# Combined side transfers, grouped Gram matmuls, a separate q norm and a later cast of the scan weights

**Profiler page.** One profiled execution on the slowest core, in us unless ns is written; L12 is line 12 of the kernel. 1 busy time (PEld: TensorE's weight loads), 2 busy tenths in 40 slices (PEclk: granted clock), 3 DMA queues, 4 the chain that ended last, 5 costly groups with the idle time before them and its releaser, 6 DMA issues.

```text
span 402.3 us, 13432 instructions; the slowest of 8 cores (400.4 to 402.3 us)
## 1 busy us (share of the span) xinstructions
PE 356.7 (89%) x5025; PEld 324.4 (81%) x5025; DVE 282.1 (70%) x1282; ACT 188.8 (47%) x560; POOL 199.7 (50%) x419
## 2 busy tenths in 40 slices
PE   3579997579999997488999998499999999999996
PEld 3579993578898885378798996299999999999995
DVE  4857755697875659734576757767777777777775
ACT  3768536766655555535675555384124451111110
POOL 6211210255777676053655556455555554556774
PEclk9999999599999999599999999669999987999999
DMA  5776660252222000062223100000000000000101
GB/s 141 218 161 144 129 205 2 45 134 63 64 56 68 18 2 2 0 151 58 59 54 68 30 0 2 3 5 4 3 5 3 4 4 5 6 3 5 33 23 33
DMA packets 15507, 20.25 MB, mean 50 GB/s; under 512 B 8873, under 2 KB 9929, under 8 KB 15410
## 3 DMA queue, kind: packets, MB, share of 16 engines
q1 hardware_dynamic: 13376, 14.20, 15.0%
q0 software_dynamic: 1696, 4.84, 4.9%
q10 hardware_dynamic: 370, 0.35, 0.5%
HBM read 7.00 MB, written 0.79 MB: 19 GB/s over the span
## 4 chain that ended last, share of the span: by engine, by line
PE 52%; DVE 15%; POOL 12%; issue 9%; DMA 7%; ACT 4%; SPq 1%; POOLq 0%; DVEq 0%
PE bank L828 13%; PE bank L923 10%; POOL below L678 9%; PE bank L945 5%; PE bank L757 5%; DMA taps<-xh 4%; PE bank L853 3%; PE bank L835 3%; PE bank L864 2%; DMA x_rows<-in_x 2%; PE bank L862 2%; PE bank L882 2%; PE bank L979 2%; PE bank L874 2%; PE bank L717 1%
## 5 line engine op out<-in xcount | busy, mean ns | idle before, releaser
L923 PE MATMUL bank<-fronts,w_part 112*128 112x32 bf16 x2274 | 116.5, 182 | 3.1 <-DVE fronts L1612 1.7
L678 POOL TENSOR_TENSOR below<-fronts 112x64 f32<-112x64 f32 (+1 forms) x256 | 74.8, 292 | 63.0 <-DVE fronts L1642 56.9
L923 PEld LDWEIGHTS bank<-fronts,w_part 112*128 112x128 bf16 x2274 | 91.2, 98 | 6.3 <-issue 1.7
L945 PE MATMUL bank<-fronts,w_part 112*128 112x64 bf16 (+1 forms) x1155 | 81.6, 199 | 0.0
L828 PE MATMUL bank<-w_conv,taps 128*128 128x288 f32 x504 | 77.3, 299 | 0.4 <-ACT v_ring L1147 0.2
L1642 DVE TENSOR_TENSOR fronts<-bank,below 112x32 f32<-112x32 f32 x508 | 75.9, 187 | 1.8 <-PE bank L923 0.6
L828 PEld LDWEIGHTS bank<-w_conv,taps 128*128 128x128 f32 x504 | 70.2, 188 | 2.0 <-ACT v_ring L1147 0.9
L945 PEld LDWEIGHTS bank<-fronts,w_part 112*128 112x128 bf16 x1155 | 59.0, 100 | 0.0
L585 POOL TENSOR_TENSOR qk_lo<-qk_now,qk_hi 128x384 fp32r<-128x384 f32 x30 | 31.4, 1050 | 40.6 <-ACT v_ring L1147 36.0
L1143 ACT CAST qk_hi<-bank 128x192 fp32r<-128x192 f32 x60 | 20.1, 335 | 34.6 <-PE bank L835 29.0
L979 PE MATMUL bank<-fronts,one_part 112*128 112x128 bf16 (+3 forms) x196 | 33.7, 229 | 0.3 <-DVE fronts L1642 0.3
(11 more groups left out here) (207 smaller groups left out, 669.0 us busy)
## 6 DMA issues: line engine op xcount, KB each, us to landing
taps<-xm SPq DMA_DIRECT2D x19, 160.0 KB, 2.6
taps<-xh SPq DMA_DIRECT2D x31, 80.0 KB, 2.7
taps<-xm SPq DMA_DIRECT2D x21, 63.0 KB, 3.0
taps_c<-taps SPq DMA_DIRECT2D x30, 40.0 KB, 2.0
taps_c<-taps SPq DMA_DIRECT2D x30, 36.0 KB, 2.0
raw<-in_raw_small SPq DMA_DIRECT2D x1, 720.0 KB, 5.6
raw<-in_taps SPq DMA_DIRECT2D x1, 720.0 KB, 8.2
raw<-in_raw_small POOLq DMA_DIRECT2D x1, 720.0 KB, 6.6
```

What stands on the lines that cost most here:

```text
L678: pool.tensor_tensor(below[0:SPAN, s % BELOWS, at:, :], fronts[0:SPAN, s % FRONTS, at:2, 1:1 + U], upper(s, at, 2 - at)[:, :, 1:1 + U], AL ...
L923: mm = pe.matmul(out, w_part[part][0:SPAN, 3 * way + du, :], front[:, :, du:du + U], start=first and du == 0, stop=last and du == 2, skip_ ...
L945: pe.matmul(rest_out(m, part, len(piece)), w_part[order][0:SPAN, 3 * way_to(m - LAG * part) + du, :], front[:, :, du:du + U], start=order ...
```

**Timings so far.**

| | us |
|---|---|
| median of 3 runs | 403.8 |
| the profiled execution, its own time | 404.21 |
| its span on the slowest core | 402.3 |
| PE busy | 356.7 (89%) |
| DVE busy | 282.1 (70%) |
| POOL busy | 199.7 (50%) |
| ACT busy | 188.8 (47%) |

**Computes.**

```python
def _L0_conv_ref(x, w_qkv, w_dw, w_proj):
    qkv = conv1x1(x, w_qkv); qkv = depthwise3x3(qkv, w_dw)
    q, k, v = split(qkv, 3)                 # 48 channels each, 8 heads of 6
    q, k = _l2norm(q), _l2norm(k)           # over the 4096 pixels
    attn = softmax(einsum('bhdn,bhen->bhde', q, k) * 6 ** -0.5)
    return conv1x1(einsum('bhde,bhen->bhdn', attn, v), w_proj)

def _L1_conv_ref(x, ...):                   # _L2_conv_ref is the same
    qkv = depthwise3x3(conv1x1(x, w_hidden) + b_hidden, w_dw) + b_dw
    q, k, v = split(qkv, 3)                 # 96 channels each
    out = irfft2(rfft2(q patches 8x8) * rfft2(k patches 8x8))
    return conv1x1(v * layernorm_over_channels(out), w_out) + b_out

def _L3_conv_ref(x, ...):                   # down, up, right, left
    nxt = row + conv1d(carry, w, b)         # one step per row or column

x = x + _L0(_gn(x)); x = x + _L1(_gn(x)); x = x + _L2(_gn(x)); x = x + _L3(_gn(x))
```

**Change tried.** There are four parts.

- In phases 1 and 2 the two outer column shifts of the moved rows (`dx` 0 and 2) are written by one transfer for each `dy` in place of two, so four transfers a slab and not six. The order of the partitions in `taps_c`, and of the weights that go with it, changes to suit.
- The Gram matmul computes columns of k alone (48 in place of 112), for four blocks together after the last block of a slab, from a ring of eight blocks in place of four.
- The squared norm of q, which was the diagonal of the Gram matrix, is now summed by GpSimd from the folded blocks, two blocks at a time, and reduced over the partitions by four matmuls of one column. GpSimd's loads of constants are issued between these steps.
- ScalarE loads the square-root table ahead of the mixing, and casts the scan weights behind the weight rounding of phase 1 in place of ahead of the norm.

```diff
-        qk0 = put("qk0", 4, 2 * HALF)
+        qk0 = put("qk0", QK_RING, 2 * HALF)          # QK_RING = 8
+        q_square, q_total = put("q_square", 2, 2, C), put("q_total", 2, C)
...
-        def move_rows(eng, phase, o, dx):
+        def move_middle(eng, phase, o):
...
-            src = xm[h + WHOLE:h + C, e] if o and dx == 1 else taps[WHOLE:C, k, dx]
+            src = xm[h + WHOLE:h + C, e] if o else taps[WHOLE:C, k, 1]
             for dy in range(2):
-                at = PART * (3 * dy + dx)
+                at = 3 * PART * dy
                 eng.dma_start(taps_c[at:at + PART, k, 0:STAGED - dy, :].bitcast(F32), src[:, dy:, :].bitcast(F32)).then_inc(done, 16)
+
+        def move_sides(eng, phase, o):
+
+            k = o % SLOTS
+            done = second_rows if o == 1 else c_ready[k]
+            for dy in range(2):
+                at = 3 * PART * dy + PART
+                dst = taps_c[at:at + 2 * PART, k, 0:STAGED - dy, :]
+                eng.dma_start(dst.bitcast(F32), taps[WHOLE:C, k, 0:3:2, dy:, :].bitcast(F32)).then_inc(done, 16)
...
-                move_rows(pool, l + 1, 1, 1)
+                move_middle(pool, l + 1, 1)
                 pool.wait_ge(staged, (l + 1) * SLABS + 2)
-                move_rows(pool, l + 1, 1, 0)
-                move_rows(pool, l + 1, 1, 2)
+                move_sides(pool, l + 1, 1)
...
+            def square_pair(j):
+
+                pool.wait_ge(att_evac, 2 * j + 2)
+                q = qk0[:, 2 * j % QK_RING:2 * j % QK_RING + 2, 0:C]
+                if j == 0:
+                    pool.tensor_tensor(q_total[:, :, :], q, q, ALU.mult).then_inc(q_squared, 1)
+                    return
+                pool.tensor_tensor(q_square[:, j % 2], q, q, ALU.mult).then_inc(q_squared, 1)
+                pool.wait_ge(q_squared, j + 1)
+                wait(pool, q_added, j - 1)
+                pool.tensor_tensor(q_total[:, :, :], q_total[:, :, :], q_square[:, j % 2], ALU.add).then_inc(q_added, 1)
...
+            gated = {1: ATT_LOADS, 4: LOADS[0:1], 6: LOADS[1:2], 8: LOADS[2:3], 10: LOADS[3:]}
+            for j in range(SUMMED_PAIRS):            # 15
+                square_pair(j)
+                for dst, src in gated.get(j, []):
+                    pool.dma_start(dst, src).then_inc(att_loaded if j == 1 else loaded, 16)
...
+            for b in range(2 * SUMMED_PAIRS, SLABS * BLOCKS):
+                square_last(b)
...
             def products(b):
                 pe.wait_ge(att_evac, b + 1)
-                v = qk0[:, b % 4, 0:QK]
-                return pe.matmul(ps_gram[0:QK, 0:QK], v, v, start=(b == 0), stop=(b == SLABS * BLOCKS - 1))
+                v = qk0[:, b % QK_RING, 0:QK]
+                return pe.matmul(ps_gram[0:QK, 0:C], v, qk0[:, b % QK_RING, HALF:QK], start=(b == 0), stop=(b == SLABS * BLOCKS - 1))
...
-                    if b >= 3:
-                        mm = products(b - 3)
                     if k == BLOCKS - 1:
+                        for n in range(max(b - 6, 0), b - 2):
+                            mm = products(n)
                         mm.then_inc(slot_free, 1)
...
+            last = q_square[:, SUMMED_PAIRS % 2]
+            for n, squares in enumerate((q_total[:, 0, :], q_total[:, 1, :], last[:, 0, :], last[:, 1, :])):
+                mm = pe.matmul(bank[1][0:C, 0:1], squares, ones48[:, 0:1], start=(n == 0), stop=(n == 3))
+            mm.then_inc(q_norm, 1)
...
-            act.wait_ge(att_dve, 2)
-            act.activation(r2[0:C, :], r1[0:C, :], ACT.Sqrt, bias=zero[0:C, :], scale=1.0).then_inc(att_act, 1)
+            act.wait_ge(q_norm, 1)
+            act.activation(r2[0:C, :], bank[1][0:C, 0:1], ACT.Sqrt, bias=zero[0:C, :], scale=1.0).then_inc(att_act, 1)
...
             act.copy(one_part[:, :], eye).then_inc(scan_first, 1)
+            act.activation(gstd[:, :], eps[:, :], ACT.Sqrt, bias=zero[:, :], scale=1.0).then_inc(table_loaded, 1)
             for e in range(PAIRS):
                 act.wait_ge(x_stat, PAIRS + e + 1)
                 act.copy(x_pair(e), ps_mix[e][:, :]).then_inc(mix_added, 1)
...
-            act.copy(w_part[0][0:SPAN], w_scan[0:SPAN]).then_inc(scan_first, 1)
+            act.wait_ge(table_loaded, 2)
...
                     round_weights(2, 2)
+                    act.copy(w_part[0][0:SPAN], w_scan[0:SPAN]).then_inc(scan_first, 1)
...
             def fold(o, k):
...
                 dve.wait_ge(att_half, b + 1)
-                dve.tensor_tensor(qk_pairs[:, b % 4, :, 0:C], q_k[0], q_k[1], ALU.add)
+                wait(dve, q_squared, (b - QK_RING) // 2 + 1)
+                dve.tensor_tensor(qk_pairs[:, b % QK_RING, :, 0:C], q_k[0], q_k[1], ALU.add)
...
-            then_wait(dve.tensor_tensor(A1, ps_gram[0:C, 0:C], eye[0:C, 0:C], ALU.mult))
-            dve.tensor_reduce(R1, A1, AX_X, ALU.add).then_inc(att_dve, 1)
```

More of the change, by code:

```diff
@@ L37 @@
 RING = 4
+QK_RING = 8
 HEADS, HD = 8, C // 8
@@ L189, in build @@
         att_dve, att_pe, att_act, att_sub, att_exp = sem("att_dve"), sem("att_pe"), sem("att_act"), sem("att_sub"), sem("att_exp")
+        q_squared, q_added, q_norm = sem("q_squared"), sem("q_added"), sem("q_norm")
         v_turned, v_chan_ready, mixed, mix_added = sem("v_turned"), sem("v_chan_ready"), sem("mixed"), sem("mix_added")
@@ L284, in moves @@
             whole = (0, 0) if o == 0 else (2, 0) if phase == 0 else (3, 0)
-            return (whole[0], 3 if phase == 0 else 6)
+            return (whole[0], 3 if phase == 0 else 4)
         def moved(phase, o):
@@ L299, in wait_rows_moved @@
             if phase and o == 1:
-                eng.wait_ge(second_rows, 16 * 6 * phase)
+                eng.wait_ge(second_rows, 16 * 4 * phase)
             elif phase == 0 and o == 0:
@@ L329, in build @@
         RAW_LOADS = 3
+        SUMMED_PAIRS = SLABS * BLOCKS // 2 - 1
         FIRST_LOADS = [(first_consts[:, :], d["first_consts"])]
@@ L459, in move_third @@
                 eng.dma_start(taps[WHOLE * dy:WHOLE * (dy + 1), k, 2, 0:SLAB_ROWS, 0:W - 1].bitcast(F32), src[:, dy:dy + SLAB_ROWS, 1:W].bitcast(F32)).then_inc(done, 16)
-        def move_rows(eng, phase, o, dx):
+        def move_middle(eng, phase, o):
             k, e, h = o % SLOTS, (o // 2) % 2, HALF * (o % 2)
-            done = second_rows if phase and o == 1 else c_ready[k]
-            src = xm[h + WHOLE:h + C, e] if o and dx == 1 else taps[WHOLE:C, k, dx]
+            done = second_rows if o == 1 else c_ready[k]
+            src = xm[h + WHOLE:h + C, e] if o else taps[WHOLE:C, k, 1]
             for dy in range(2):
-                at = PART * (3 * dy + dx)
+                at = 3 * PART * dy
                 eng.dma_start(taps_c[at:at + PART, k, 0:STAGED - dy, :].bitcast(F32), src[:, dy:, :].bitcast(F32)).then_inc(done, 16)
+        def move_sides(eng, phase, o):
+            k = o % SLOTS
+            done = second_rows if o == 1 else c_ready[k]
+            for dy in range(2):
+                at = 3 * PART * dy + PART
+                dst = taps_c[at:at + 2 * PART, k, 0:STAGED - dy, :]
+                eng.dma_start(dst.bitcast(F32), taps[WHOLE:C, k, 0:3:2, dy:, :].bitcast(F32)).then_inc(done, 16)
         @block.sync
@@ L495, in _ @@
                             sp.wait_ge(edge_clear, phase)
-                            move_rows(sp, phase, 0, 1)
+                            move_middle(sp, phase, 0)
                             sp.wait_ge(staged, phase * SLABS + 1)
-                            move_rows(sp, phase, 0, 0)
-                            move_rows(sp, phase, 0, 2)
+                            move_sides(sp, phase, 0)
                         if o >= 2:
@@ L506, in _ @@
                                 sp.wait_ge(staged, phase * SLABS + o)
-                                move_rows(sp, phase, o - 1, 0)
-                                move_rows(sp, phase, o - 1, 2)
-                            move_rows(sp, phase, o, 1)
+                                move_sides(sp, phase, o - 1)
+                            move_middle(sp, phase, o)
                         if o == SLABS - 1:
                             sp.wait_ge(staged, phase * SLABS + o + 1)
-                            move_rows(sp, phase, o, 0)
-                            move_rows(sp, phase, o, 2)
+                            move_sides(sp, phase, o)
             for q in range(OUT_PARTS):
@@ L549, in _, with square_last @@
             move_third(pool, 0, taps[WHOLE:HALF, 0, 1], first_rows)
[L550 to L558, removed]
+            def square_pair(j):
[8 more added lines that the diff above has]
+                pool.tensor_tensor(q_total[:, :, :], q_total[:, :, :], q_square[:, j % 2], ALU.add).then_inc(q_added, 1)
+            def square_last(b):
+                pool.wait_ge(att_evac, b + 1)
+                q = qk0[:, b % QK_RING, 0:C]
+                pool.tensor_tensor(q_square[:, (SUMMED_PAIRS) % 2, b % 2, :], q, q, ALU.mult).then_inc(q_squared, 1)
+            gated = {1: ATT_LOADS, 4: LOADS[0:1], 6: LOADS[1:2], 8: LOADS[2:3], 10: LOADS[3:]}
```

(23 more changed lines are left out.)

**Forecast.** TensorE was taken to pace the attention and convolution phases, with a serial ScalarE and VectorE chain between them. Terms -1.7 + 0.3 - 0.6 - 1.2 + 0.2 = -3.0 us gave 400.8 us, range 398.6 to 402.8.

**Outcome.** The edit hardly moved the run time (-0.46%).

The changed kernel takes 401.74 us (median of 15 runs) against 403.84 us of the kernel before, also 15 runs. The ratio is 0.9954, with a 95% interval of 0.9940 to 0.9968: 0.46% faster.

What follows compares the result with a forecast made beforehand.

Steps and rivals of the forecast that it cites:

- The norm's root: Norm after the mixing: loading the square-root table during ScalarE's wait and casting the scan weights later saves 1.7 us.
- the moved cast: Next phase: the later cast of scan weights delays ScalarE's first saves by about 1.1 us, charged at 0.3 us.
- Row moves: Second convolution phase: two fewer GpSimd issues save about 1.0 us, landing up to 0.7 us later; net minus 0.6 us.
- Gram matmuls: Attention: 48 output columns for 112 cut each product from 0.20 to 0.15-0.17 us; about minus 1.2 us over 29 products.
- q norm: Attention: GpSimd's squares and four one-column matmuls start the q norm's root some 0.2 us later.
- The way to be slower: Attention's 32 blocks: GpSimd's squares and sums slow VectorE's folds, late squares delay the softmax; 5 us lost, 405.5 us.

**Why the prediction held, and where it was off.**

The prediction was 400.8 us with a range of 398.6 to 402.8 us, from five terms that summed to -3.0 us. The kernel went from 403.84 to 401.74 us, -2.1 us. The time lies in the range, and the saving is 0.9 us smaller than forecast. The main cause of the gain is ScalarE's part: with the square-root table loaded early and the cast of the scan weights moved, and nothing else changed, the kernel took 401.51 us, ratio 0.9943. The rest of the change nets to about nothing: the Gram part alone gave a ratio of 1.0003 and the combined transfers alone 1.0005.

That the total came near is partly luck. In the profiled executions the first frequency layer won 1.0 us more than forecast, the second 0.4 us less, and the scan lost 0.85 us that no term held. These misses largely cancel, and the attention's -1.12 us against -1.0 us came about in another way than forecast.

- **The norm's root (-1.7 us, and +0.3 for the moved cast).** The root had stood behind a cast of 1.15 us and a table load of 1.28 us, though its input was ready. The mechanism held: with this part alone the root ends 1.86 us earlier, counted from the norm's first matmul. The charge for the moved cast was wrong in sign. ScalarE's first saves did come late, by 0.84 us against that shift, yet the first frequency layer got 2.27 us shorter, not 1.4. VectorE has the longer path there, and it got rid of a stall: before, an operation that otherwise takes 0.22 us took 2.50 us while GpSimd worked on two subtractions of 1.98 us together, and with the cast moved it runs ahead of them. That this is worth the extra 0.4 us is read from the traces; no run changed the order of the two engines alone. The Trainium skill, SBUF — State Buffer, in the part on the two separate sides, calls the port pair of VectorE and GpSimd "an exclusive lock, not a bandwidth split". The trace agrees in that VectorE's operation ended 0.09 us behind GpSimd's second one. The page gives the pair to whichever starts first, though, and VectorE's operation is recorded as starting 0.43 us ahead of GpSimd's first.
- **Row moves (-0.6 us).** The term was mis-sized. It counted 1.0 us of issue saved in the second layer and 0.4 us given back at the landing. With the combined transfers alone the layer was 0.17 us shorter. The chain from the first issue to the landing went from 4.05 to 3.80 us: of the 0.82 us that GpSimd no longer spends issuing, 0.61 us came back as a later landing, 3.15 us for 2.54. The Trainium skill, DMA: Bandwidth & Descriptors, in the anatomy of one DMA, puts a transfer that GpSimd issues at a fixed 2.0 us plus its bytes at 436 GB/s, by which 40 KB more would cost an estimated 0.1 us. The medians of GpSimd's transfers agree for 80 KB against 40 KB (2.6 us for 2.5) but not for 72 KB against 36 KB (3.0 us for 2.6) nor for the one on the chain, and these measured prices decide.
- **Gram matmuls (-1.2 us).** The attention got 1.12 us shorter, but not as this step had it, which was that each product saves TensorE 0.03 to 0.05 us by its narrower output. The product is 0.05 us shorter, and the seven convolution matmuls beside it 0.04 us longer: with the products narrow and still behind every block, a block takes 1.13 us for 1.14, an estimated 0.3 us over 28 blocks. That kernel's attention took 57.41 us for 58.27, and of the 0.86 us, 1.00 us was won in the first eight blocks behind the first slab and 0.21 us lost again in the next eight. There, before the change, the next slab's rows landed late, behind two loads of constants that GpSimd had just issued, and VectorE and then TensorE waited for them. The change issues these loads 4.7 us later, and VectorE's cast of the rows begins 1.25 us earlier. On the one core of the kernel before whose rows came early in that execution and whose later blocks weren't held up, the attention took 57.28 us, wide products and all. That the number came near was luck. The cause is read from the traces; no run moved the loads alone. Standing together brought the products another 0.26 us.
- **q norm (+0.2 us).** The size was near and the cause another: from the start of the last convolution block to the next norm the change takes 0.10 us more, but with the same q norm and the products apart only 0.03 us more. The rest comes with the grouping, which leaves seven products in place of four behind the last block.
- **What no term held: the scan, +0.85 us.** The prediction took the scan to be untouched. Its own instructions are, but their place in VectorE's program is not. The Gram part puts 22 more instructions in front of it. The kernel before with 22 waits added that wait for nothing, and no other edit, lost 1.05 us in the scan and took 405.02 us, ratio 1.0029. The changed kernel with two more such waits took 400.43 us, its scan at 145.31 us for 146.46.
- **The way to be slower** was that GpSimd's squares would slow VectorE's folds by 0.1 us in each of 32 blocks. It did not come: the attention was shorter on seven of eight cores, and the softmax's root began 0.10 us later behind the last convolution matmul.

The stages of the two profiled executions sum to -2.84 us, while the measured time fell by 2.1 us. The profiled pair flatters the change: its median over the cores fell by 2.97 us, over all recorded executions by 1.9 us (400.8 to 398.9). The measured time is that of the slowest core, and in the profiled execution of the changed kernel one core spent part of the attention's early blocks at the lower clock level of 1.2 GHz; its attention took 59.3 us for 57.2. The same was seen on one core in the runs with the Gram part alone and with the 22 waits, but not in the other four. The change doesn't make a slow core likelier as far as the executions on record show: the slowest core was over 2 us behind the median in 2 of 15 of them, and in 4 of 35 before.

**What to carry to other kernels.**

Look at what stands in an engine's queue between the arrival of an input and the operation that reads it: a table load and a cast that serve a later stage cost 1.9 us there, and moving them was worth more than all the rest. A transfer of twice the size saves an issue and pays at the landing, here 0.61 of 0.82 us, so merging helps little where the landing is what is waited for. When a part of a change also moves something in passing, as the loads of constants here, look at the rows of each stretch before crediting the part with the gain: a product that is 0.05 us shorter by its own row made a block only 0.01 us shorter. In a loop in which each step waits for the one before, count the instructions in front of it: an edit elsewhere can shift the loop against the points of delay, so test a gain or loss in an untouched stage by adding a few empty waits before explaining it by anything else.

**What the runs showed of the hardware that was not expected.**

VectorE can start an instruction 0.1 to 0.2 us late once every 128 instructions, always behind the same counts from the start of the program, on the core examined in all eight kernels. In a loop with slack it isn't seen. In this scan, with four VectorE instructions a step over most of its length, it costs 0 to 0.46 us each, by which of them it falls on, 0.70 to 1.99 us over eight places. That two waits more matter was shown by a run.

What happens there is argued, not shown. The profile's DMA part has transfers of instructions, the same before and after, in two queues. This row is one of them (packets, MB, share):

```profile
q14 instruction: 26, 0.21, 0.2%
```

That is 8 KB a packet; the other queue, with 39 packets and 0.64 MB, has 16 KB a packet. The Trainium skill, Vector Engine (DVE) Microarchitecture Reference, in Instruction fetch and dispatch, has each instruction at exactly 64 bytes, so that 128 instructions would be an estimated 8 KB. The sizes agree. So do the times: on core 2 of the kernel before, of the changed one, and of the one with two more waits, an 8 KB transfer of this queue starts 6 to 10 VectorE instructions behind each of the eight places. This points to the change from one fetched piece of program to the next. No run tested it.
